# Mamba layer and routed experts on one core: the lead-in rebuilt, the last group's h*C shared between two engines

### Which function is being tuned?

```python
# attention part (mamba), x: (2, 2048, 128), DIN = 256, N = 16 states, 4 taps
xn = layer_norm(_layernorm(x))                      # two normalisations in a row
u, z = split(xn @ in_proj_w)
u = silu(depthwise_causal_conv(u, conv_w, conv_b))
dt, Bm, Cm = split(u @ x_proj_w)
delta = softplus(dt @ dt_proj_w + dt_proj_b)
A = -exp(A_log)
h_t = exp(delta_t * A) * h_{t-1} + delta_t * B_t * u_t   # a scan over 2048 steps, twice (batch)
y = sum_n h * C + u * D
x = x + (layer_normed x) + (y * silu(z)) @ out_proj_w
# feed-forward part: each of the 4096 rows goes to one of 8 experts (argmax of a score)
x = x + alpha * (xs + relu(h @ W1.T + b1) @ W2.T + b2) + (1 - alpha) * xs
```

### Which lines change?

- Loads: x comes in five parts instead of four (two of 4 blocks first), and the weights are waited for by use and no longer all together. `conv_w` comes as one row of one partition and is spread over the partitions by two matmuls with a row of ones; VectorE folds the taps, half by half. Two further matmuls have no use for the result (`warm_up(2)`).
- The norms go in three parts; A is spread and copied earlier, with 4 copies instead of 32.
- The softplus of chunk 0 goes by halves, with other operations; B of chunk 0 is replicated ahead of C; chunk 1's silu, both silu(z) and the diagonal of D move from the lead-in to tile 13 of chunk 0.
- In chunk 0 the work for the next chunks moves to later tiles (1, 6, 8, 16 become 14, 15, 16, 22).
- In the last group of the last chunk GpSimd multiplies tiles 28 and 29 one at a time and VectorE tiles 30 and 31; TensorE adds the residual ahead of the last sum, and sums by tile. Of VectorE's 24 statistics 18 stand after the last gate.

```diff
@@ sync
+            load_x(0)
+            load_x(1)
             sp.wait_ge(zeroed, 1)
...
+            def first_replicate():
...
+                for st in range(S):
+                    sp.dma_start(bc_rep[DG * st:DG * st + DG, 0, 0:J, :],
+                                 src[st:st + 1, 0:J, :].broadcast_to([DG, J, C])).then_inc(first_b_landed, 16)
+                for gr in range(G):
+                    if gr % Q == 0:
+                        sp.wait_ge((first_delta, delta_ready)[gr // Q], 1)
+                    delta_group(gr, range(2) if gr == 0 else range(S))
+                    if gr == 1:
+                        for st in range(S):
+                            sp.dma_start(bc_rep[DG * st:DG * st + DG, 0, J:2 * J, :],
+                                         src[st:st + 1, J:2 * J, :].broadcast_to([DG, J, C])).then_inc(bcrep_landed, 16)
@@ gpsimd (the order of softplus steps and groups is as before)
-            pool.wait_ge(weights_in, 16 * WEIGHT_LOADS)
-            for k in range(TAPS):
-                last = g.tensor_tensor(w_tap[:, k, :], win[:, 0:DIN], conv_rep[:, :, k], ALU.mult)
-            last.then_inc(wtap_ready, 1)
...
+            def last_group(f):
+                for k in range(K - J, K - LAST_ON_DVE):
+                    pool.wait_ge(scan_done, K * f + k + 1)
+                    hk = h[:, k % H_RING, :]
+                    g.tensor_tensor(hk, hk, bc_rep[:, f % 2, J + k % J, :], ALU.mult).then_inc(hc_done, 1)
@@ vector
+            variances(0, *NORM_PARTS[0])
+            dve.wait_ge(conv_in, 32)
+            dve.wait_ge(taps_mm, 2)
+            fold_taps(0)
+            inner_variances(0, *NORM_PARTS[0])
+            fold_taps(1)
+            norm_factors(0, *NORM_PARTS[0])
...
+            lower = first_error(0)
+            first_delta_u(0, lower)
+            upper = first_error(1)
+            first_delta_u(1, upper)
+            norm_factors(2, *NORM_PARTS[2])
...
+            for k in range(K - LAST_ON_DVE, K):
+                dve.wait_ge(scan_done, K * (CHUNKS - 1) + k + 1)
+                hk = h[:, k % H_RING, :]
+                v.tensor_tensor(hk, hk, bc_rep[:, (CHUNKS - 1) % 2, J + k % J, :], ALU.mult).then_inc(last_hc, 1)
             dve.wait_ge(x1_done, CHUNKS - 2)
-            for i in range(SCORED):
+            for i in range(SCORED // 4):
+                v.bn_stats(stats[:, i, :], x_all[:, i, :])
+            gate(CHUNKS - 1, 1)
+            for i in range(SCORED // 4, SCORED):
                 last = v.bn_stats(stats[:, i, :], x_all[:, i, :])
             last.then_inc(x1stats_done, 1)
-            gate(CHUNKS - 1, 1)
@@ scalar
-            act.wait_ge(weights_in, 16 * WEIGHT_LOADS)
...
+            def first_logs():
+                for half in range(HALVES):
+                    act.wait_ge(dmm_done, half + 1)
+                    a.activation(ln[:, half, :], pa[1 - half][:, :], ACT.Abs,
+                                 bias=dt_bias[:, half:half + 1]).then_inc(dact_done, 1)
+                    act.wait_ge(dact_done, half + 1)
+                    a.activation(e[:, half, :], ln[:, half, :], ACT.Exp, scale=-1.0).then_inc(first_e, 1)
+                a.preload_act_table_set("natural_log")
+                for half in range(HALVES):
+                    act.wait_ge(first_e, half + 1)
+                    a.activation(ln[:, half, :], e[:, half, :], ACT.Ln, bias=1.0).then_inc(first_ln, 1)
...
+            def second_silu():
+                to_silu()
+                silu_u(1, 0, y_ps)
+                silu_u(1, 1, y_ps)
+                silu_z(0, 0)
+                silu_z(0, 1)
+                silu_z(1, 0, y_ps)
+                silu_z(1, 1, y_ps)
+                to_exp()
...
                 for k in range(K):
                     exp_tile(f, k)
-                    if first and k == 1:
+                    first_chunk = isinstance(f, int) and f == 0
+                    if first_chunk and k == 13:
+                        second_silu()
+                    if first and k == (14 if first_chunk else 1):
                         normalise(f + 2)
-                    if second and k == 6:
+                    if second and k == (15 if first_chunk else 6):
                         bc_out(f + 1)
-                    if second and k == 8:
+                    if second and k == (16 if first_chunk else 8):
                         softplus_parts(f + 1)
-                    if second and k == 16:
+                    if second and k == (22 if first_chunk else 16):
                         softplus_logs(f + 1)
...
-                    if first and k == 16:
+                    if first and k == (22 if first_chunk else 16):
                         to_silu()
@@ tensor
+            pe.wait_ge(conv_in, 32)
+            for half in range(HALVES):
+                t.matmul(conv_ps[half][:, :], one_row[:, :], conv_row[:, C * half:C * half + C],
+                         start=True, stop=True).then_inc(taps_mm, 1)
+            warm_up(2)
             transpose_x(0)
...
+            def last_sum():
+                f = CHUNKS - 1
+                for k in range(K - 2 * J, K):
+                    if k == K - 2 * J:
+                        pe.wait_ge(hc_done, K * f + K - J)
+                    elif K - J <= k < K - LAST_ON_DVE:
+                        pe.wait_ge(hc_done, K * f + k + 1)
+                    elif k >= K - LAST_ON_DVE:
+                        pe.wait_ge(last_hc, k - K + LAST_ON_DVE + 1)
+                    q = k // J % Q
+                    last = t.matmul(y_ps[1][DG * q:DG * q + DG, :], gather[:, :], h[:, k % H_RING, :],
+                                    start=False, stop=(k % J == J - 1))
+                last.then_inc(nsum_done, 1)
+
             walk(pe, body)
-            sum_states(CHUNKS - 1, 3)
             pe.wait_ge(x1_done, CHUNKS - 1)
-            project_out(CHUNKS - 1)
+            project_base(CHUNKS - 1)
+            last_sum()
+            project_y(CHUNKS - 1)
```

More of the change, by code:

```diff
@@ L37, in mamba_layer @@
     UZ = 3
+    LAST_ON_DVE = 2
     PAD = TAPS - 1
-    EARLY = 2 * CB
+    X_PARTS = ((0, CB), (CB, 2 * CB), (2 * CB, 4 * CB), (4 * CB, 6 * CB), (6 * CB, 8 * CB))
+    NORM_PARTS = ((0, CB), (CB, 2 * CB), (2 * CB, BLOCKS))
     assert DM == P and N == S * J and K % H_RING == 0 and 2 * N + R <= P
@@ L107, in mamba_layer @@
         y_ps = [bank("y_ps0"), bank("y_ps1")]
+        conv_ps = y_ps
         pa = [bank("pa0"), bank("pa1")]
-        x_in = [sem(f"x_in{i}") for i in range(BLOCKS // 8)]
-        weights_in = sem("weights_in")
+        x_in = [sem(f"x_in{i}") for i in range(len(X_PARTS))]
+        conv_in = sem("conv_in")
+        taps_mm = sem("taps_mm")
+        cols_in = sem("cols_in")
+        xproj_in = sem("xproj_in")
+        late_in = sem("late_in")
+        first_e = sem("first_e")
+        first_ln = sem("first_ln")
+        first_relu = sem("first_relu")
+        first_step = sem("first_step")
+        first_delta = sem("first_delta")
+        first_w = sem("first_w")
+        first_b_landed = sem("first_b_landed")
         small_landed = sem("small_landed")
@@ L252, in bc_replicate, with delta_group @@
                     sp.dma_start(dst, src[st:st + 1, :, :].broadcast_to([DG, 2 * J, C])).then_inc(bcrep_landed, 16)
+            def delta_group(gr, parts=range(S)):
+                half, q = divmod(gr, Q)
+                for st in parts:
+                    sp.dma_start(delta_rep[DG * st:DG * st + DG, gr, :],
+                                 delta[DG * q:DG * q + DG, half, :]).then_inc(drep_landed[gr], 16)
             def delta_replicate(n):
@@ L257, in delta_replicate @@
                 for gr in range(G):
[L258 to L266, removed]
+                    sp.wait_ge(exp_done, K * n - K + J * gr + J)
+                    delta_group(gr)
+            def first_replicate():
+                sp.wait_ge(bc_ready, 1)
+                sp.dma_start(bc_scratch, bc[0:2 * N, :]).then_inc(scr_written, 16)
+                sp.wait_ge(scr_written, 16)
+                src = bc_scratch.rearrange("(j s) t -> s j t", s=S)
+                for st in range(S):
[9 more added lines that the diff above has]
+                                         src[st:st + 1, J:2 * J, :].broadcast_to([DG, J, C])).then_inc(bcrep_landed, 16)
+            first_replicate()
             def body(f, first, second, finish):
@@ L351, in body @@
                         softplus_step(f + 1, gr - 2)
+                    if not second and gr == G - 1:
+                        last_group(f)
+                        continue
                     pool.wait_ge(scan_done, K * f + J * gr + J)
@@ L369, in variances @@
                 for i in range(lo, hi):
-                    if i % 8 == 0:
-                        dve.wait_ge(x_in[i // 8], 16)
+                    for j, (start, _) in enumerate(X_PARTS):
+                        if i == start:
+                            dve.wait_ge(x_in[j], 16)
                     last = v.bn_stats(stats[:, i, :], x_all[:, i, :])
```

(173 more changed lines are left out.)

159 lines of the change are left out of this document (72 added, 87 removed).

### What did one profiled run look like?

The page is one execution under the profiler, slowest core; times in us unless marked ns, Lnnn a source line. Parts: engine busy times, 40 slices in busy tenths (PEclk is TensorE's granted clock), DMA queues, the critical chain, the costliest instruction groups (busy, mean ns, idle before and its releaser), DMA issues. The chain is left out here.

```text
span 675.8 us, 8904 instructions
## 1 busy us (share of the span) xinstructions
PE 486.8 (72%) x1999; PEld 234.6 (35%) x1999; DVE 573.2 (85%) x976; ACT 384.9 (57%) x660; POOL 477.3 (71%) x282
## 2 busy tenths in 40 slices
PE   0896668877886986787698674777884614978883
PEld 0342212222331322233133221323441413977773
DVE  2469999999999999999999999999997592755553
ACT  1578955774785667577567656644551102656552
POOL 5504797698679769858967975996665444777774
PEclk9997879887987988799798786977897855999998
DMA  7074625404603531450362147147102497878760
GB/s 183 4 160 93 125 65 106 85 20 104 128 0 78 110 65 31 97 124 0 89 120 44 42 104 203 29 96 206 74 0 124 144 245 272 323 282 296 260 229 17
DMA packets 45965, 80.69 MB, mean 119 GB/s; under 512 B 9006, under 2 KB 18546, under 8 KB 45681
## 3 DMA queue, kind: packets, MB, share of 16 engines
q1 hardware_dynamic: 41408, 74.67, 41.0%
q0 software_dynamic: 2496, 4.76, 2.8%
q10 hardware_dynamic: 2032, 0.95, 0.7%
HBM read 31.46 MB, written 9.45 MB: 61 GB/s over the span
## 5 line engine op out<-in xcount | busy, mean ns | idle before, releaser
L449 DVE TENSOR_TENSOR_SCAN h<-da,carry,dbu 128x512 f32<-128x512 f32 x256 | 313.8, 1268 | 1.6 <-ACT da L608 1.6
L362 POOL TENSOR_TENSOR h<-h,bc_rep 128x2048 f32<-128x2048 f32 x64 | 289.9, 4529 | 12.6 <-POOL carry L354 12.6
L608 ACT ACTIVATE da<-delta_rep,a_rep 128x512 f32<-128x512 f32 x256 | 173.1, 716 | 98.2 <-DVE h L449 97.5
L437 DVE TENSOR_TENSOR dbu<-w_ps,bc_rep 128x512 f32<-128x512 f32 x256 | 163.5, 687 | 0.0
L767 PE MATMUL y_ps<-h,gather 128*32 128x512 f32 x512 | 137.8, 688 | 25.5 <-POOL h L362 25.5
L749 PE MATMUL w_ps<-w,spread 128*128 (+1 forms) x128 | 82.2, 728 | 71.4 <-DVE dbu L437 70.5
L767 PEld LDWEIGHTS y_ps<-h,gather 128*32 128x32 f32 x512 | 30.4, 125 | 138.7 <-issue 94.2
L354 POOL COPY carry<-h 128x4 f32 (+1 forms) x64 | 12.1, 189 | 83.0 <-DVE h L449 83.0
L712 PE MATMUL pa<-xn_t,w_tap 128*128 (+1 forms) x128 | 59.6, 612 | 1.6 <-ACT xn_t L531 1.0
L749 PEld LDWEIGHTS w_ps<-w,spread 128*128 128x128 f32 x128 | 22.8, 212 | 109.0 <-issue 69.5
L1103 POOL DMA_INDIRECT rows<-x_rows,id_in x39 | 38.2, 978 | 21.3 <-issue 10.7
(11 more groups left out here) (188 smaller groups left out, 614.5 us busy)
## 6 DMA issues: line engine op xcount, KB each, us to landing
now<-record SPq DMA_DIRECT2D x39, 579.0 KB, 3.8
bc_rep<-bc_scratch SPq DMA_DIRECT2D x32, 512.0 KB, 10.1
delta_rep<-delta SPq DMA_DIRECT2D x256, 64.0 KB, 2.0
record<-w_turned SPq DMA_DIRECT2D x2, 2048.0 KB, 11.0
x_rows<-x_ext SPq DMA_DIRECT2D x4, 532.0 KB, 8.5
x_ext<-in_L_attn_x SPq DMA_DIRECT2D x4, 512.0 KB, 9.8
xn_t<-in_L_ffn_W SPq DMA_DIRECT2D x1, 2048.0 KB, 9.5
w_turned<-xn_t SPq DMA_DIRECT2D x1, 2048.0 KB, 14.4
```

Source lines behind the costliest of these rows:

```text
L362: g.tensor_tensor(hk, hk, c_rep, ALU.mult).then_inc(hc_done, J)
L437: v.tensor_tensor(dbu[k % 2][:, :], w_ps[gr % 2][:, :], bc_rep[:, at(f % 2, 1), j, :].rearrange("p o t -> p (o t)"), ALU.mult).then_inc(mu ...
L449: v.tensor_tensor_scan(h[:, k % H_RING, :], da[:, k % DA_RING, :], dbu[k % 2][:, :], carry[:, at(slot(f), 1), k], ALU.mult, ALU.add).then_ ...
L608: a.activation(da[:, k % DA_RING, :], delta_rep[:, gr, :], ACT.Exp, scale=a_rep[:, gr, j:j + 1]).then_inc(exp_done, 1)
```

### How fast was the old version?

| what | value |
|---|---|
| median of three executions | 676.22 us |
| the profiled execution: its own time / its span | 677.56 / 675.8 us |
| VectorE busy | 573.2 us (85%) |
| PE, ACT, POOL busy | 486.8, 384.9, 477.3 us |
| VectorE busy from 50 to 110 us | 59.94 us |
| VectorE busy from 110 to 450 us | 338.40 us |
| scan of one tile on VectorE (L449) | 1268 ns, x256 |
| h*C of one group on GpSimd (L362) | 4529 ns, x64 |
| softplus step of a chunk on GpSimd (L334) | 2361 ns, x7 |
| exp of one tile on ScalarE (L608) | 716 ns, x256 |

### What happened to the run time?

Change in run time: +0.51%.

The changed kernel takes 680.59 us (median of 6 executions, 677.67 to 681.86) against 676.75 us for the kernel before (6 executions, 675.74 to 677.37): ratio 1.0051, 95% interval [1.0028, 1.0074]. It is slower, by 0.5%. The profiled execution of after is the quickest of its six, 677.67 us with a span of 675.9 us, against 677.56 and 675.8 us before; the trace shows where time moved, but little of the 3.8 us between the medians.

The account below looks back on a forecast made before the run. VectorE, busy without a break from first scan to last, was taken as the bound: 676.2 - 8.5 (lead-in) + 11 (stall at tile 24) - 4.5 (tail) = 674.2 us, stated as 673.5 us; range 668.5 to 678 us.

Parts of the forecast that it names:

- 1.1 us of slack: Chunk 0, before the change: the sum needed by tile 24 ended at 92.86 us, tile 24 needed it at 93.95 us.
- First scan near 43 us, 8.5 us won: Lead-in: loads by use (about 3 us), softplus halves, moved silu and 4 copies of A bring the first scan from 51.48 us.
- Tile 24 will wait about 11 us: Chunk 0: logarithms now follow tile 22, GpSimd's order has not moved, so tile 24 waits 9.5 us, about 11 with ScalarE's backlog.
- the term for ScalarE's backlog: Chunk 0: silu work stands in front of the logarithms on ScalarE, raising tile 24's wait from 9.5 to about 11 us.
- six tiles, 10.6 us: Chunk 0: chunk 1's logarithms come behind tile 22 instead of 16, 10.6 us later counted from the first scan.
- The tail gives 4.5 us: Layer's end: sums by tile start near 515 us instead of 519.83; 18 statistics behind the gate (3.5 us) give some back.
- the case that came: Strongest way to slower: ScalarE, packed between tiles 13 and 22, falls behind; stall 15 us, tail 3, 680 us; slower overall 0.16.
- moved its sum the other way: Whole kernel: 674.2 us lowered to 673.5 us, as the bounds of the stall reach further down than up.

### Why was the prediction wrong?

**The main cause.** In chunk 0 GpSimd stands in order in front of chunk 1's logarithms while h*C of tiles 8 to 15 is due, and tile 24 cannot be scanned until those are multiplied and summed. The change put the logarithms behind tile 22 instead of 16 and left GpSimd's order as it was. VectorE, which sets the layer's time, waited 7.9 us at tile 24, and with 4.9 us at tile 8 and 1.6 us at tile 16 the waits came to 14.4 us, more than the 11.2 us by which the first scan came sooner. With GpSimd's softplus steps moved behind two more groups and nothing else changed, the kernel took 674.45 us where the kernel before took 677.24 (ratio 0.9953, against 1.0051 of the change as it stands). With the logarithms put behind tile 17, the wait fell from 7.9 to 2.3 us and the time to 674.74 us (ratio 0.9967). Either undoes the loss.

The waits of chunk 0 are one stall in three parts. Counted from the first scan, GpSimd began chunk 1's softplus after 37.4 us (21.8 before), 15.6 us later; less the 1.1 us of slack that tile 24 had, that makes 14.5 us, and the three waits were 14.4 us. With the logarithms behind tile 17 it began 10.0 us later than before, which makes 8.9 us, and the waits were 8.7 us.

**First scan near 43 us, 8.5 us won: about right, rather too little.** The traced execution had 40.31 us (11.2 us won); of four others with the same lead-in two had 40.3 us, the others 43.13 and 42.00 us.

**Tile 24 will wait about 11 us: the mechanism was right, the term for ScalarE's backlog too small.** The prediction counted six tiles, 10.6 us, less 1.1 us of slack, and put ScalarE's backlog at 1.5 us: 11 us. The stall was 14.4 us, of which 7.9 us stood at tile 24 and 6.5 us, at tiles 8 and 16, were not looked for. The step that failed is the backlog term, and with it the look at the one chain that had been tight before. The change also moved silu of chunk 1 to tile 13, and TensorE, in order too, now waits for it ahead of the spread of w that tile 8 needs: TensorE stood idle for 10.6 us and VectorE for 4.9 us. This wait then moved the logarithms as well, since the exponential of tile 22 takes the place of tile 14 in the ring of da and waits for its scan: 10.6 less 1.1 plus 4.9 is the 14.4 us.

The matmuls behind the gap ran slowly too: four of z took 3.78 us, and 1.88 us before the gap; TensorE's granted clock was 1.00 until 44 us, with the last matmul done at 42.2 us, and 0.50 (1.2 GHz) from 45 to 58 us.

With the projection of z moved one spread later the wait went to tile 12, 5.0 us, and the logarithms started at the same moment (72.15 us, 72.11 in the change), so it is ScalarE's work from the silu on that is waited for, wherever TensorE asks. No run put the silu elsewhere. With the lead-in and chunk 0 of the change but the old tail the kernel took 682.45 us against 677.24: a loss of 5.2 us, where the prediction's terms give 11 - 8.5 = 2.5 us.

**The tail gives 4.5 us: mis-sized.** The new tail alone took 674.48 us against 677.24, so 2.8 us. The last sum did start 5.2 us sooner against the last scans, but it was no quicker (6.68 us, 5.87 before), and the 18 statistics and the aggregates behind the gate held the layer's end until 528.8 us, 2.4 us beyond ScalarE's output. Of the 3.2 us that were left, the experts took part back, a term that the prediction did not have. From their start to the end of the span they took 145.1 and 145.0 us in the two traces with the old tail and 145.7 to 147.7 us in the six with the new one (146.8 in the change). In all six TensorE entered them slower: it stood idle for 5.4 us ahead of its first matmuls there (3.2 with the old tail), the granted clock was 0.50 or 0.51, that is 1.2 GHz nearly throughout, over the first 10 us of the stage, where it had been 0.69 and 0.68 on average (both levels in turn), the score matmuls took 3.58 us (3.09 and 3.30), and the scores were copied 7.4 us after the stage's start (6.5 and 6.7). That is 0.7 to 0.9 us; the rest of the difference varies from trace to trace.

**Why the median lies above the trace.** The traced execution of the change ends 0.1 us after the one before, and the median is 3.8 us higher; this difference is not explained. TensorE's pace at the start may be part of it. The first projection of chunk 0 took 7.1, 8.8 or 9.5 us in traces with the same lead-in. With a third useless matmul in front, which closes the idle time ahead of it, the median was 678.04 us against 677.27 of the kernel before (ratio 1.0016 [1.0004, 1.0028]), about 2.4 us less than the change's 1.0051 [1.0028, 1.0074]. On TensorE's changing start the Trainium skill, "TensorE: Matmul & The Clock Gate", Part 1, says that the number of slow matmuls at a kernel's start differs from run to run of the same kernel; the traces here, of kernels with the same lead-in, agree, with 2.4 us between the quickest and the slowest. But the two traces with a slow start were not of slow executions (672.50 us where that kernel's median was 674.74, and 674.52 us where it was 674.45), and with the third matmul the range of times was still 4.3 us. What spreads these executions stays open.

**The range.** The prediction named the case that came, 680 us with ScalarE's silu work packed between tiles 13 and 22, waits of 15 us (14.4 us measured) and 3 us from the tail (2.8 us measured), though not quite by its way: no scan waited for an exponential of ScalarE, it was TensorE's and GpSimd's waits for ScalarE that reached VectorE. It then left this case out of a range that ended at 678 us; it also moved its sum the other way, from 674.2 to 673.5 us, with no row for it.

### What carries over to other kernels?

When work for later is moved from a lead-in into the stream, go through every in-order engine and ask what now stands behind it: an engine that waits for next-chunk work holds back current-chunk work that the bottleneck needs within one turn of its ring. A sooner start is worth little while the chain that fills the first turn of the ring keeps its own pace (here 11.2 us sooner brought 14.4 us of waits), so change the waiting engine's order along with the place of the work. A tail is as long as its slowest engine: work laid behind the last gate must fit in the time that the others need.

### What did the runs show of the hardware that was not expected?

- One lead-in, three paces: the same 16 recorded matmuls of the first projection took 7.11, 8.80 and 9.47 us. With 8.80 us the granted clock reads 0.50 from 17 to 19 us, with 9.47 us it reads 1.00 throughout. With the lead-in of the kernel before they took 8.76 and 9.71 us in two traces, the first at 1.00 throughout. The pace has to be read from durations there.
- After a gap of 10.6 us on TensorE, four matmuls of 128x512 took 3.78 us instead of 1.88 us. The granted clock went from 1.00 to 0.50 between 44 and 45 us, with TensorE idle since 42.2 us, and read 1.00 again from 59 us.
- An idle time of 5.4 us instead of 3.2 us on TensorE at the end of the layer went with a granted clock of 0.50 instead of 0.69 and 0.68 over the first 10 us of the experts, in every trace with the new tail.
- Waits did not add up: with the wait at tile 8 gone from there, tiles 16 and 24 were scanned within 0.13 us of the same moment (75.42 and 97.45 us, against 75.38 and 97.58).
